# Selective scan: product of du and B written over B's broadcast in PSUM, in halves of 512 columns

## The diff under test

The tile dBu is dropped. VectorE now works in halves of 512 columns (index c). For each it writes du times psB back into the same half of psB and lets the scan read it from there; the second half's scan starts from the last column of the first half's state. As psB is overwritten, TensorE broadcasts B again for each j, one half at a time, each as soon as the scan of that half of step j-1 has ended. The additions into psY are interleaved with these broadcasts by halves, and the products of an iteration come after them instead of before. VectorE's gating of the finished sequence (GATE) moves from iteration 1 to iteration 0 of the next sequence.

```diff
-        dBu = sb("dBu", [P, NH2, L])
-        GATE, NORM_Y, NORM_F, NORM_X, SPLIT, DELTA = 1, 4, 7, 10, 11, (13, 14)
+        GATE, NORM_Y, NORM_F, NORM_X, SPLIT, DELTA = 0, 4, 7, 10, 11, (13, 14)
...
-                            pool.wait_ge(scans, j + 1)
+                            pool.wait_ge(scans, (j + 1) * NB)
...
-                def broadcast_b(it):
+                def broadcast_b(j, c):
+                    it = j // NH2
                     b, n = it // NS, it % NS
-                    if n == 0:
+                    if j % (NS * NH2) == 0 and c == 0:
                         pe.wait_ge(stack_ready, b + 1)
-                    if it:
-                        pe.wait_ge(dBu_ready, it * NH2)
-                    else:
+                    if j:
+                        pe.wait_ge(scans, (j - 1) * NB + c + 1)
+                    elif c == 0:
                         pe.wait_ge(bank_used, FILLED)
-                    for c in range(NB):
-                        last = nc.tensor.matmul(psB[:, half(c)], sel[:, n, :], stack[:, b % 2, half(c)], start=True, stop=True)
-                    last.then_inc(bB_done, 1)
+                    nc.tensor.matmul(psB[:, half(c)], sel[:, n, :], stack[:, b % 2, half(c)], start=True, stop=True).then_inc(bB_done, 1)
...
                     for n in range(NS):
                         it = b * NS + n
                         more = it + 1 < B * NS
-                        if more:
-                            broadcast_b(it + 1)
+                        for h in range(NH2):
                             for c in range(NB):
-                                broadcast_c(it + 1, c)
+                                if more or h == 0:
+                                    broadcast_b(it * NH2 + h + 1, c)
+                                if h == 0 and more:
+                                    broadcast_c(it + 1, c)
+                                if it:
+                                    sum_states(it - 1, h, c)
                         for product_n in products(n, b, b >= 1, b + 1 < B):
                             product(*product_n)
-                        if it:
-                            sum_states(it - 1)
...
-                            nc.vector.tensor_tensor(dBu[:, h, :], du[:, b % 2, h, :], psB[:], ALU.mult).then_inc(dBu_ready, 1)
-                            dve.wait_ge(dBu_ready, j + 1)
-                            dve.wait_ge(dA_ready, j + 1)
-                            if j >= STATES:
-                                dve.wait_ge(y_done, j - STATES + 1)
-                            nc.vector.tensor_tensor_scan(state[:, j % STATES, :], dA[:, j % SLOTS, :], dBu[:, h, :], 0.0,
-                                                         ALU.mult, ALU.add).then_inc(scans, 1)
+                            for c in range(NB):
+                                dve.wait_ge(bB_done, j * NB + c + 1)
+                                nc.vector.tensor_tensor(psB[:, half(c)], du[:, b % 2, h, half(c)], psB[:, half(c)], ALU.mult).then_inc(dBu_ready, 1)
+                                dve.wait_ge(dBu_ready, j * NB + c + 1)
+                                if c == 0:
+                                    dve.wait_ge(dA_ready, j + 1)
+                                    if j >= STATES:
+                                        dve.wait_ge(y_done, j - STATES + 1)
+                                else:
+                                    dve.wait_ge(scans, j * NB + c)
+                                nc.vector.tensor_tensor_scan(state[:, j % STATES, half(c)], dA[:, j % SLOTS, half(c)], psB[:, half(c)],
+                                                             0.0 if c == 0 else state[:, j % STATES, c * HB - 1:c * HB],
+                                                             ALU.mult, ALU.add).then_inc(scans, 1)
```

More of the change, by code:

```diff
@@ L408, in broadcast_c, with sum_states @@
                     nc.tensor.matmul(bank, sel[:, NS + n, :], stack[:, b % 2, half(c)], start=True, stop=True).then_inc(bC_done, 1)
[L410 to L414, removed]
+                def sum_states(it, h, c):
+                    j = it * NH2 + h
+                    if c == 0:
+                        if it % NS == 0 and it and h == 0:
+                            pe.wait_ge(y_used, it // NS * NH2)
                         pe.wait_ge(hc_ready, j + 1)
-                        for c in range(NB):
-                            last = nc.tensor.matmul(psY[h][:, half(c)], ident[:], state[:, j % STATES, half(c)],
-                                                    start=(it % NS == 0), stop=(it % NS == NS - 1))
+                    last = nc.tensor.matmul(psY[h][:, half(c)], ident[:], state[:, j % STATES, half(c)],
+                                            start=(it % NS == 0), stop=(it % NS == NS - 1))
+                    if c == NB - 1:
                         last.then_inc(y_done, 1)
@@ L423, in _ @@
                         product(*product_n)
-                broadcast_b(0)
+                for c in range(NB):
+                    broadcast_b(0, c)
                 for c in range(NB):
@@ L430, in _ @@
                         more = it + 1 < B * NS
-                        if more:
-                            broadcast_b(it + 1)
+                        for h in range(NH2):
                             for c in range(NB):
-                                broadcast_c(it + 1, c)
+                                if more or h == 0:
[4 more added lines that the diff above has]
+                                    sum_states(it - 1, h, c)
                         for product_n in products(n, b, b >= 1, b + 1 < B):
                             product(*product_n)
-                        if it:
-                            sum_states(it - 1)
-                sum_states(B * NS - 1)
+                for h in range(NH2):
+                    for c in range(NB):
+                        sum_states(B * NS - 1, h, c)
                 for product_n in products(OUT, B, True, False):
@@ L530, in _ @@
                             if j >= SLOTS:
-                                act.wait_ge(scans, j - SLOTS + 1)
+                                act.wait_ge(scans, (j - SLOTS + 1) * NB)
                             nc.scalar.activation(dA[:, j % SLOTS, :], delta[:, b % 2, h, :], ACT.Exp, scale=a_neg[:, h, n:n + 1]).then_inc(dA_ready, 1)
```

## What the kernel has to compute

```python
dA  = exp(einsum('bld,dn->lbdn', delta, A))
dBu = einsum('bld,bln,bdl->lbdn', delta, B, u)      # du = delta*u, times B
def step(carry, inp):
    a, bu, c = inp
    carry = a * carry + bu
    return carry, einsum('bdn,bn->bd', carry, c)
```

## Where the time went without the edit

| | before |
|---|---|
| time, median of 3 (lowest to highest) | 2077.59 us (2077.54 to 2078.14) |
| time of the profiled execution | 2078.79 us |
| its span | 2076.8 us |
| TensorE (PE) busy | 1717.4 us (83%) |
| VectorE (DVE) busy | 1611.7 us (78%) |
| GpSimd (POOL) busy | 578.2 us (28%) |
| scan steps | from 66 to 723 us of the span |

### Its profile

One profiled execution on the slowest core, in us unless ns is written; L12 is line 12 of the kernel. 1 busy time (PEld: TensorE's weight loads), 2 busy tenths in 40 slices (PEclk: granted clock), 3 DMA queues, 4 the chain that ended last, 5 costly groups with the idle time before them and its releaser, 6 DMA issues. The chain is left out here.

```text
span 2076.8 us, 20334 instructions
## 1 busy us (share of the span) xinstructions
PE 1717.4 (83%) x7297; PEld 727.9 (35%) x7376; DVE 1611.7 (78%) x2051; ACT 955.2 (46%) x1126; POOL 578.2 (28%) x239
## 2 busy tenths in 40 slices
PE   4587676678666655699999999999999889999997
PEld 2232332233232232123333333333333365555554
DVE  1999999999999946688888888888886245555555
ACT  3555346435433212056666666666667612222221
POOL 1555867858768934400000000000000000000000
PEclk9697798788887875589999999999999979999998
DMA  2000000000000003151111111111100000000000
GB/s 59 0 0 0 0 0 0 0 0 0 1 0 0 0 34 79 59 108 25 24 32 35 25 27 24 24 24 24 24 2 1 1 0 5 5 5 5 5 5 10
DMA packets 28671, 35.21 MB, mean 17 GB/s; under 512 B 6824, under 2 KB 14768, under 8 KB 28592
## 3 DMA queue, kind: packets, MB, share of 16 engines
q1 hardware_dynamic: 28592, 34.17, 7.8%
HBM read 25.37 MB, written 8.39 MB: 16 GB/s over the span
## 5 line engine op out<-in xcount | busy, mean ns | idle before, releaser
L1059 DVE TENSOR_REDUCE mpiece<-banks 128x1 f32<-128x512 f32 x1024 | 642.1, 683 | 89.9 <-PE banks L875 83.8
L999 ACT ACTIVATE probs<-psS 128x1024 f32<-128x1024 f32 x512 | 496.2, 1021 | 274.3 <-PE psS L891 257.9
L327 POOL TENSOR_TENSOR state<-state,cbc 128x1024 f32<-128x1024 f32 x128 | 396.7, 3113 | 182.7 <-DVE state L640 181.2
L640 DVE TENSOR_TENSOR_SCAN state<-dA,dBu 128x1024 f32<-128x1024 f32 x128 | 405.1, 3165 | 4.4
L875 PE MATMUL banks<-k_stack,q_stack 96*128 96x512 bf16 x1024 | 371.7, 401 | 22.0 <-DVE mpiece L1059 21.2
L891 PE MATMUL psS<-q_stack,k_stack 128*128 128x512 bf16 x945 | 288.5, 381 | 5.0 <-ACT probs L999 0.8
L417 PE MATMUL psY<-state,ident 128*128 128x512 f32 x512 | 275.1, 686 | 19.9 <-DVE xx L588 13.3
L901 PE MATMUL banks<-probs,vq 128*32 128x512 f32 x2048 | 273.3, 605 | 0.0
L1353 ACT ACTIVATE gate<-psA 128x512 f32<-128x512 f32 x128 | 76.4, 598 | 284.1 <-PE psU L1323 284.1
L1387 DVE TENSOR_TENSOR hT<-gate,psU 128x512 f32<-128x512 f32 x128 | 87.3, 687 | 141.3 <-ACT gate L1353 141.3
L833 POOL COPY vq<-v_all 128x256 f32<-128x256 f32 x16 | 6.4, 402 | 683.7 <-PE banks L901 683.7
(11 more groups left out here) (171 smaller groups left out, 1441.3 us busy)
## 6 DMA issues: line engine op xcount, KB each, us to landing
q_stack<-scratch SPq DMA_DIRECT2D x144, 64.0 KB
k_stack<-scratch SPq DMA_DIRECT2D x144, 64.0 KB
scratch<-probs SPq DMA_DIRECT2D x24, 256.0 KB
out<-xs SPq DMA_DIRECT2D x8, 256.0 KB, 2.3
w<-in_w1T SPq DMA_DIRECT2D x1, 1024.0 KB, 13.8
w<-in_w3T SPq DMA_DIRECT2D x1, 1024.0 KB, 16.5
q_stack<-m_parts SPq DMA_DIRECT2D x48, 8.0 KB, 1.8
xs<-in_x SPq DMA_DIRECT2D x1, 512.0 KB
```

The source lines that it names most:

```text
L327: nc.gpsimd.tensor_tensor(state[:, j % STATES, :], state[:, j % STATES, :], cbc[:, n % 2, :], ALU.mult).then_inc(hc_ready, 1)
L640: nc.vector.tensor_tensor_scan(state[:, j % STATES, :], dA[:, j % SLOTS, :], dBu[:, h, :], 0.0, ALU.mult, ALU.add).then_inc(scans, 1)
L999: nc.scalar.activation(probs[:, u % 2, pair, :], psS[:, pair, :], ACT.Exp, scale=SCALE).then_inc(exp_done, 1)
L1059: nc.vector.reduce_max(mpiece[:, i % 2, n:n + 1], next_slot(), AX).then_inc(slot_emptied, 1)
```

## Forecast, written ahead of the run

The prediction took VectorE to bound the scan stage: 2077.6 us, less 75 for shorter steps, plus some 33 given back by TensorE, a SiLU and the gating, made 2036 us, range 1995 to 2078.

## Measured

Faster: a run takes 3.2% less time than it did.

| | before | after |
|---|---|---|
| time, median | 2077.86 us (2077.54 to 2079.26, 4 runs) | 2012.17 us (2011.78 to 2013.96, 4 runs) |
| ratio, 95% interval | | 0.9684 (0.9667 to 0.9701) |
| span of the profiled execution | 2076.8 us | 2009.9 us |
| VectorE busy in the span | 1611.7 us | 1513.7 us |
| GpSimd busy in the span | 578.2 us | 462.7 us |

What follows compares the result with a forecast made beforehand.

Steps and rivals of the forecast that it cites:

- an input in PSUM frees an instruction: Scan stage on VectorE: a scan with both inputs in SBUF is held while GpSimd works; one input in PSUM removes that.
- VectorE's shorter step shows directly: Scan stage: VectorE, busy 99.08 of 100 us, bounds it, so its shorter step shows in the end if TensorE keeps up.
- The shorter steps: VectorE's product and scan: about 3.8 us a step against 4.4 before, removing about 75 us over 128 steps.
- What TensorE gives back: B's broadcasts by halves, released 1.9 us before VectorE needs them, queue among products and convolutions: about 20 us lost.
- The SiLU term: A later SiLU in ScalarE delays dA, which the scan needs: 9 us lost.
- The gating: VectorE's gating of the finished sequence now waits for the last additions into psY: 5 us lost.
- The strongest way to the other side: Scan held with an input in PSUM too, leaving only the halves' fixed cost and stalls: about 2130 us; slower given 0.17.

## Looking back

### Why the prediction was right, and what it had wrong in size

**The main cause.** In the kernel before, the scan read two operands from SBUF and was held whenever GpSimd's multiplication ran; reading one of them from PSUM ended the hold. With all else of the changed kernel kept and only the product put back into SBUF, the kernel took 2193.3 us instead of 2012.2, and the first half's scan 2613 ns instead of 1220. With GpSimd's multiplication cut to 8 columns, the old kernel's scan fell from a median of 3179 ns to 2291, while the new kernel's scans stayed at 1220 and 1279 ns. The Trainium skill says the same in "SBUF — State Buffer", section "Who interferes with whom": a VectorE instruction with two SBUF inputs contends with a GpSimd instruction that reads SBUF, and outside the two-port modes one with at most one SBUF input does not. The traces agree on both. The state column from which the second half starts also lies in SBUF, and that scan isn't held either (1278 to 1282 ns).

The prediction had read from one row that an input in PSUM frees an instruction: the old product, with one input there, took 1.19 us beside GpSimd. It had no time of the product without GpSimd to compare. The run with GpSimd's multiplication cut to 8 columns has that time: 1200 ns on average against 1194. So the reading was right.

**How much it was worth.** With the multiplication cut to 8 columns the old kernel took 1946.3 us, 132 us less, and the changed kernel 1989.3 us, 23 us less (one run each). The change so removed 109 us of what GpSimd's multiplication costs, and its halves and refills cost 43 us (1989.3 - 1946.3). That leaves the 66 us that were gained.

**That VectorE's shorter step shows directly** was right: in the stage before, VectorE was busy for 655.6 of 669.6 us, and the stage became 68 us shorter and the kernel 65.7 us.

The forecast was a sum: shorter steps, less 33 us that TensorE, a SiLU and the gating give back. Its terms are compared below from the start of one VectorE instruction to the start of the next, with its waits counted apart, between the stage's first product and the gating behind its last scan. That stretch went from 664.5 to 595.6 us. The busy times of single groups don't add up to it, because a scan's row ends 0.07 to 0.09 us after the next product has begun, once in each old step and twice in each new one.

**The shorter steps, forecast at 75 us, gave 70 us.** Products and scans together fell from 552.5 to 482.3 us, from 4.32 to 3.77 us a step. The forecast had 4.4, from 1.19 + 3.18 = 4.37, and 3.8: the step of the changed kernel was right, and the old step was taken too long, as its two durations overlap by 0.07 us (the scan from 75.50 us for 3.43 us ends at 78.93, and the next product begins at 78.86). In clean stretches a step went from 4.58 to 3.75 us; where GpSimd had fallen behind, the old scans were held for less, down to 2290 ns.

**VectorE's other work was missing from the sum.** Norm centring, the update of delta, gating and the like became 22 us shorter (105.5 to 83.8 us): the centring of x took 1226 ns instead of 2902, the update of delta 1299 instead of 2239. They too read two operands from SBUF. The old GpSimd product took 3113 ns on average and GpSimd ran four of them back to back for 13.97 us at one place, across the centring; now it averages 2402 ns. The hold went both ways. Four of the five old centrings of x began with 2.24 us of a GpSimd product still to run and took 3.32 us; in the changed kernel no GpSimd instruction overlaps one. The same holds with the product in SBUF in halves, in the changed kernel as in the old one, and in PSUM at full width, where GpSimd's product averages 2401 to 2414 ns. So the halves alone or PSUM alone are enough to free this work; why GpSimd falls behind in the old kernel alone was not separated.

**What TensorE gives back was forecast at 20 us and measured at 15.9 us,** in 15 waits for B's broadcast of at most 1.4 us, of the kind foreseen: a convolution of 3.60 us stands between two broadcasts. TensorE's mean granted clock in the stage rose from 0.83 to 0.91, and its additions into psY averaged 635 ns instead of the 686 that I had reckoned with.

**The SiLU term was forecast at 9 us and measured at some 5 us.** Once in each of the three sequences ScalarE's four SiLU and two table loads run late, and a scan waits for dA: 3.3 us, and twice 0.9 us. The list of waits does not name ScalarE for them; the timelines show it, as dA is written from 149.01 us and the scan begins at 150.25 us. **The gating, forecast at 5 us, cost 2 us more than before:** three new waits for the last additions took 4.0 us, and the fourth, at the stage's end, is 4.5 us and was 6.5 before. In all these waits rose by 23 us (6.5 to 29.5) where 33 were forecast.

So the sum of 2036 us came out 24 us too high. The steps gave 5 us less than forecast, the other work 22 us more, and the losses were 10 us smaller; 3 us of this were lost outside the stretch: -5 + 22 + 10 - 3 = 24 us. The term that was missing is the other element-wise work, and all three losses were taken too large. The two errors pull the same way and add up; the forecast range of 1995 to 2078 us was wide enough to hold them.

**The strongest way to the other side,** about 2130 us if the scan is held with an input in PSUM too, did not happen. The kernel with the halves' product in SBUF shows what it would have cost, and that is more than 2130: 2193 us.

**The halves are not where the time is gained; they are what lets the gain stand.** In place at full width VectorE waited 96.8 us for B and the kernel took 2064.1 us. In halves one half is refilled while VectorE works on the other, and the waits for B fall to 15.9 us. Put on the old kernel alone, with its operand in SBUF, the halves cost 107 us.

### What to carry to other kernels

If a VectorE instruction with two SBUF inputs has a longest and a shortest time far apart and GpSimd works beside it, look whether one input can lie in PSUM: first compare the shortest duration in the trace with the mean, since the difference is the prize, here 3165 against 2290 ns in each of 128 scans, less what the rearrangement costs, here 43 us. If the PSUM tile is then overwritten in place, split it, so that its refill runs under the other half. And in counting what a hold costs, count the small instructions around it and GpSimd's own delays as well, not just the group at the top of the page.

### What the runs showed of the hardware that was not expected

A VectorE multiplication by a constant of only 8 elements a partition took 1310 ns beside GpSimd's multiplication and 171 ns without: it has a single input, in SBUF, and was held all the same. The Trainium skill, "SBUF — State Buffer", section "Who interferes with whom", counts `tensor_scalar` and casts among those that can use both ports and so contend; the 8 scalings in each of two lines and the casts (1023 against 683 ns) agree with it. The same section of the Trainium skill has it that whoever comes second blocks fully; here the scaling begins at 284.97 us and ends at 286.28 us, and GpSimd's product, from 283.90 us for 2.35 us, ends at 286.25 us.

The scan over 1024 columns takes 2286 ns unheld when it reads PSUM and 2290 ns at the shortest when it reads SBUF, while a product of as many columns takes 1227 ns. "DVE: opcode table, instruction layouts, handler registers and perf-mode slots" of the Trainium skill, section "Datapath and trigger behaviour", says that the scan runs at half throughput, and the traces agree. So PSUM makes the scan no faster in itself; it only ends the waiting.
